# Four picked tiles a batch in two float32r halves, their one-hots written in bf16 and widened by ScalarE

**Profile.** How to read it: one execution, slowest core, us unless ns; L and a number is a source line. 1 busy time by engine, 2 the same in 40 slices (tenths; PEclk the granted TensorE clock), 3 DMA queues, 4 the chain that set the end, 5 groups by cost and what they waited for, 6 DMA issues and landing times.

```text
span 6830.6 us, 108443 instructions
## 1 busy us (share of the span) xinstructions
PE 5921.2 (87%) x36722; PEld 4390.8 (64%) x36722; DVE 5161.8 (76%) x20494; ACT 2077.3 (30%) x3328; POOL 3198.8 (47%) x3174
## 2 busy tenths in 40 slices
PE   6999989999998888499999999984399999999983
PEld 5999978788776664266666666653266566666652
DVE  7999974788884335588778788867487787888867
ACT  3555544544554443111111111122111111111111
POOL 1121100000000002777777777764777777777773
PEclk9999999999999999699999999997699999999996
DMA  4333268787889992354554545552254545555553
GB/s 150 123 134 130 122 227 270 232 270 254 276 291 234 228 214 64 100 137 124 131 130 123 136 122 134 134 140 57 70 136 120 132 119 134 127 130 137 128 137 87
DMA packets 1152143, 1049.05 MB, mean 154 GB/s; under 512 B 465989, under 2 KB 1003029, under 8 KB 1147390
## 3 DMA queue, kind: packets, MB, share of 16 engines
q1 hardware_dynamic: 1049798, 824.47, 41.7%
q0 software_dynamic: 101776, 218.50, 13.3%
q10 hardware_dynamic: 72, 0.03, 0.0%
HBM read 586.73 MB, written 356.33 MB: 138 GB/s over the span
## 4 chain that ended last, share of the span: by engine, by line
POOL 43%; PE 22%; issue 16%; DVE 10%; DMA 7%; ACT 2%; SPq 0%; POOLq 0%; DVEq 0%; ACTq 0%
POOL arena L968 40%; PE PS L1364 14%; DMA arena<-counts 5%; PE PS L1292 4%; DVE arena L1827 4%; DVE arena L1829 2%; POOL arena L976 2%; ACT turned_pieces L1096 1%; PE PS L1391 1%; POOL segment_terms L949 1%; PE PS L1492 0%; PE PS L1485 0%; POOL arena L954 0%; PE PS L1463 0%; PE PS L1402 0%
## 5 line engine op out<-in xcount | busy, mean ns | idle before, releaser
L968 POOL DMA_INDIRECT arena<-table,arena x2844 | 2755.7, 969 | 866.7 <-issue 866.7
L1602 PE MATMUL PS<-X,arena 128*128 128x396 bf16 x8742 | 1521.3, 330 | 0.0
L1602 PEld LDWEIGHTS PS<-X,arena 128*128 128x128 bf16 x8742 | 848.3, 97 | 615.9 <-issue 3.7
L1364 PE MATMUL PS<-count_pieces,node_halves 128*128 128x512 f32 (+1 forms) x4704 | 1090.1, 389 | 31.2 <-ACT count_pieces L1038 15.7
L2293 DVE TENSOR_SCALAR arena<-shift 128x128 bf16<-128x128 bf16 x9212 | 1028.3, 215 | 3.2
L1364 PEld LDWEIGHTS PS<-count_pieces,node_halves 128*128 128x128 f32 x4704 | 861.4, 190 | 205.7 <-ACT count_pieces L1038 21.3
L1602 PE MATMUL PS<-arena 128*128 128x396 bf16 x5076 | 900.9, 330 | 0.0
L1589 PE MATMUL PS<-arena 128*128 128x132 f32 x6252 | 871.7, 299 | 19.4 <-ACT arena L1197 13.2
L1589 PEld LDWEIGHTS PS<-arena 128*128 128x128 f32 x6252 | 811.9, 204 | 72.0 <-ACT arena L1197 25.8
L1292 PE MATMUL PS<-arena 128*128 128x49 bf16 x7936 | 805.2, 278 | 23.9 <-DVE arena L1829 21.8
L1292 PEld LDWEIGHTS PS<-arena 128*128 128x128 bf16 x7936 | 777.1, 150 | 55.0 <-issue 45.5
(11 more groups left out here) (405 smaller groups left out, 4727.8 us busy)
## 6 DMA issues: line engine op xcount, KB each, us to landing
arena<-counts SPq DMA_DIRECT2D x315, 896.0 KB, 4.8
segment_sums<-arena SPq DMA_DIRECT2D x96, 2176.0 KB
counts<-arena SPq DMA_DIRECT2D x31, 3136.0 KB, 9.4
arena<-table,arena POOLq DMA_INDIRECT x2844
arena<-score_planes SPq DMA_DIRECT2D x98, 128.0 KB
vec<-edge_rows SPq DMA_DIRECT2D x188, 64.0 KB
arena<-counts SPq DMA_DIRECT2D x21, 448.0 KB, 3.3
arena<-table SPq DMA_DIRECT2D x2, 3332.0 KB
```

The costliest lines, as they stand in the source:

```text
L968: g_.indirect_dma_start(out=ring[n % RING][:, i, :], out_offset=None, in_=table_d[j][:, :], in_offset=bass.IndirectOffsetOnAxis(ap=other[: ...
L1364: last = t_.matmul(PS[:, 2 + g % 2, 0:w].rearrange("p (u r) -> p u r", r=CK), X2[:, blk, t, :], PC[:, n % 3, 0:units(g), b, :], start=(blk ...
L1602: last = t_.matmul(PS[:, 6 + p % 2, 0:SPLIT * SW], spots[p % 2][:, b, :], parts_of(b).rearrange("p t f -> p (t f)"), start=(b == 0), stop= ...
```

**Timings so far.**

- median of 3 executions: 6858.8 us (6853.3 to 6937.12)
- profiled execution: 6832.39 us, span 6830.6 us
- busy, of the span: PE 87%, VectorE 76%, ScalarE 30%, GpSimd 47%
- chain that ended last: GpSimd 43%, PE 22%, issue 16%, VectorE 10%, DMA 7%, ScalarE 2%
- 3000 to 3400 us, a stretch of the first attention layer: PE 372.42, VectorE 326.77, ScalarE 72.03, GpSimd 303.38 us busy; granted clock 0.99

**Computes.**

```python
xw = (x @ W).reshape(n, H, FH)                      # n = 6250, H = 4, FH = 32
al_s = jnp.einsum('nhf,hf->nh', xw, a_src)
al_d = jnp.einsum('nhf,hf->nh', xw, a_dst)
e = jax.nn.leaky_relu(al_s[src] + al_d[dst], NEG_SLOPE)
m = jax.ops.segment_max(e, dst, num_segments=n)
ee = jnp.exp(e - m[dst])
den = jax.ops.segment_sum(ee, dst, num_segments=n)
alpha = ee / den[dst]
out = jax.ops.segment_sum(alpha[:, :, None] * xw[src], dst, num_segments=n)
```

**Modification.** In batches 0 to 47 four tiles are picked, together: the one-hots of all four tiles (512 edges) against one block of nodes are one bf16 write of VectorE into a staging buffer of two slots, each slot three blocks; ScalarE casts a slot to float32r into one of three slots; TensorE takes the table's block, split into two float32r halves, as the stationary operand and streams the 512 columns, twice a block, into one bank. The result lies by feature. ScalarE copies it out, four small products turn it back (and make the scores with it), and ScalarE copies them into the ring. The casts are spread between ScalarE's other work of the batch before. TensorE does the segment sums of batch n-1 ahead of the scores of batch n. The two pauses of GpSimd within a batch are gone. One-hots and weighing on VectorE are interleaved in quarters.

```diff
-    SLOTS_OF_PICKS = 2
-    PAUSES = (10, 20)
+    PICKS = 4
+    SPOT_GROUP = 3
+    SPOT_SLOTS = 3
+    STAGES = 2
+    SPOT_GROUPS = -(-NB // SPOT_GROUP)
+    AHEAD_OF_SCORES = 2
+    AHEAD_OF_WEIGHTS = 5
...
-        PA = 31
-        parts3 = (X[:, :, :].rearrange("p b f -> p (b f)")[:, 0:PA * 198].bitcast(bf16).rearrange("p (b t f) -> p b t f", t=SPLIT, f=SW),
-                  AR(28168, (NB - PA) * 198).bitcast(bf16).rearrange("p (b t f) -> p b t f", t=SPLIT, f=SW))
-        spots = [AR(13056 + 3136 * t, 3136).bitcast(bf16).rearrange("p (b e) -> p b e", e=P) for t in range(SLOTS_OF_PICKS)]
-        work3 = [AR(21488 + 924 * t, 924).rearrange("p (b f) -> p b f", f=SW) for t in range(2)]
-
-        def parts_of(b):
-            return parts3[b >= PA][:, b - PA * (b >= PA), :, :]
-
-
-        PARTED = [slice(b, min(b + 7, hi)) for lo, hi in ((0, PA), (PA, NB)) for b in range(lo, hi, 7)]
-
-        def parted(blk):
-            home = blk.start >= PA
-            return parts3[home][:, blk.start - PA * home:blk.stop - PA * home, :, :]
...
-                        if k >= RING and i in PAUSES:
-
-                            pool.wait_ge(s["pick_used"], picked_ahead(j, k - 1) + PAUSES.index(i) + 1)
...
-                for blk in PARTED:
-                    c_.activation(parted(blk)[:, :, 0, :], TAB[:, blk, 0:SW], ACT.Copy).then_inc(s["part_hi"], 1)
-                for c, blk in enumerate(PARTED):
-                    act.wait_ge(s["rest"], part_count(j, c + 1))
-                    c_.activation(parted(blk)[:, :, 1, :], work3[c % 2][:, 0:blk.stop - blk.start, :], ACT.Copy)\
-                      .then_inc(s["part_mid"], 1)
-
-                def take_sums(n):
-                    for b in range(2):
-                        need(act, f"sums_stored{b}", 16 * stores_ahead(n, b))
-                        need(act, f"far_in{b}", 16 * ((n + 1 - b) // 2))
-                    for g in range(0, tiles_of(n), PER_BANK):
-                        m = sums_to(n) + g // PER_BANK
+                for blk in HALVED_ROWS:
+                    c_.activation(halves_of(blk, 0), TAB[:, blk, 0:D], ACT.Copy).then_inc(s["part_hi"], 1)
+
+                def cast_spots(i, groups):
+                    for u in groups:
+                        if not cast_by_scalar(u):
+                            continue
+                        act.wait_ge(s["pick_hot"], group_no(i, u) + 1)
+                        need(act, "pick_used", group_no(i, u) + 1 - SPOT_SLOTS)
+                        lo, hi = (f(i, u, spot_blocks(u)[0]) for f in (slot_of, stage_of))
+                        w = len(spot_blocks(u))
+                        c_.activation(spots[:, lo:lo + w, :], staged[:, hi:hi + w, :], ACT.Copy).then_inc(s["spot_cast"], 1)
+
+                def take_sums(n, groups):
+                    if groups.start == 0:
+                        for b in range(2):
+                            need(act, f"sums_stored{b}", 16 * stores_ahead(n, b))
+                            need(act, f"far_in{b}", 16 * ((n + 1 - b) // 2))
+                    for u in groups:
+                        g = PER_BANK * u
+                        m = sums_to(n) + u
                         width = min(PER_BANK, tiles_of(n) - g)
                         act.wait_ge(s["seg_sums"], m + 1)
                         c_.activation(out_rows[:, g:g + width, 0:SW],
                                       PS[:, 4 + m % 2, 0:width * SW].rearrange("p (t f) -> p t f", f=SW), ACT.Copy)\
                           .then_inc(s["sums_taken"], 1)
 
+                cast_spots(pick_batch(j, 0), range(0, SPOT_GROUPS))
                 for k in range(BATCHES):
                     n = BATCHES * j + k
-                    if k == BATCHES - 1:
-                        take_sums(n - 1)
+                    i = pick_batch(j, k)
+                    if picked(k):
+                        act.wait_ge(s["pick_used"], group_no(i + 1, 0))
+                        need(act, "picks_back", i)
+                        c_.activation(by_feature, PS[:, 6, :], ACT.Copy).then_inc(s["picks_copied"], 1)
+                    ahead = picked(k + 1)
+                    for x in range(2):
+                        if k > 0:
+                            take_sums(n - 1, range(3 * x, 3 * x + 3))
+                        if ahead:
+                            cast_spots(i + 1, range(x, x + 1))
+                    if k > 0:
+                        take_sums(n - 1, range(6, GPB))
+                    if picked(k):
+                        act.wait_ge(s["picks_back"], i + 1)
+                        c_.activation(ring[n % RING][:, BT - PICKS:BT - 1, 0:SW],
+                                      PS[:, 7, 0:3 * SW].rearrange("p (t f) -> p t f", f=SW), ACT.Copy).then_inc(s["rows_picked"], 1)
+                        c_.activation(ring[n % RING][:, BT - 1, 0:SW], PS[:, 1, P:P + SW], ACT.Copy).then_inc(s["rows_picked"], 1)
                     act.wait_ge(s[f"rows_in_{n % RING}"], 16 * rows_through(n))
-                    need(act, "rows_picked", picked_ahead(j, k + 1))
+                    if picked(k):
+                        act.wait_ge(s["rows_picked"], 2 * (i + 1))
                     need(act, "scores_turned", n)
                     c_.activation(lined.rearrange("p (h g) -> p g h", h=H), ring[n % RING][:, :, D:SW], ACT.Copy)\
                       .then_inc(s["scores_lined"], 1)
-                    if 0 < k < BATCHES - 1:
-                        take_sums(n - 1)
+                    if ahead:
+                        cast_spots(i + 1, range(AHEAD_OF_SCORES, AHEAD_OF_WEIGHTS))
                     need(act, "weights_turned", n)
                     act.wait_ge(s["logits"], n + 1)
                     c_.activation(weight, logit, ACT.Exp).then_inc(s["weights"], 1)
@@ -1221,8 +1260,10 @@
                     act.wait_ge(s["tops_turned"], n + 1)
                     c_.activation(out_rows[:, :, SW:RW], PS[:, 1, 0:H * BT].rearrange("p (h t) -> p t h", h=H), ACT.Copy)\
                       .then_inc(s["tops_in"], 1)
+                    if ahead:
+                        cast_spots(i + 1, range(AHEAD_OF_WEIGHTS, SPOT_GROUPS))
...
-            def pick_rows(j, k):
-
-                if k == 1:
-                    pe.wait_ge(s["parts_ready"], 3 * NMG + part_count(j, len(PARTED)))
-                for t in range(picks(k)):
-                    p = picked_ahead(j, k) + t
-                    need(pe, "rows_picked", p - 1)
-                    pe.wait_ge(s["pick_hot"], p + 1)
-                    for b in range(NB):
-                        last = t_.matmul(PS[:, 6 + p % 2, 0:SPLIT * SW], spots[p % 2][:, b, :], parts_of(b).rearrange("p t f -> p (t f)"),
-                                         start=(b == 0), stop=(b == NB - 1))
+            def pick_rows(j, k, groups):
+
+                i = pick_batch(j, k)
+                if groups.start == 0:
+                    need(pe, "picks_copied", i)
+                    if k == 0:
+                        pe.wait_ge(s["parts_ready"], 3 * NMG + len(HALVED_ROWS) * (j + 1))
+                for u in groups:
+                    if cast_by_scalar(u):
+                        pe.wait_ge(s["spot_cast"], cast_no(i, u) + 1)
+                    else:
+                        pe.wait_ge(s["pick_hot"], group_no(i, u) + 1)
+                    for b in spot_blocks(u):
+                        for t in range(HALF):
+                            last = t_.matmul(PS[:, 6, :], half_of(b, t), spots[:, slot_of(i, u, b), :], start=(b == 0 and t == 0),
+                                             stop=(b == NB - 1 and t == HALF - 1))
                     last.then_inc(s["pick_used"], 1)
+
+            def turn_picks(i):
+                pe.wait_ge(s["picks_copied"], i + 1)
+                need(pe, "rows_picked", 2 * i)
+                for t in range(PICKS):
+                    at = PS[:, 7, t * SW:(t + 1) * SW] if t < 3 else PS[:, 1, P:P + SW]
+                    last = t_.matmul(at, by_feature[:, t * P:(t + 1) * P], turn_back, start=True, stop=True)
+                last.then_inc(s["picks_back"], 1)
 
...
+                pick_rows(j, 0, range(0, SPOT_GROUPS))
                 for k in range(BATCHES):
                     n = BATCHES * j + k
-
-                    if k == BATCHES - 1:
+                    ahead = picked(k + 1)
+                    if k > 0:
                         segment_sums(n - 1)
+                    if picked(k):
+                        turn_picks(pick_batch(j, k))
+                    if ahead:
+                        pick_rows(j, k + 1, range(0, AHEAD_OF_SCORES))
                     turn_scores(n)
-                    if 0 < k < BATCHES - 1:
-                        segment_sums(n - 1)
+                    if ahead:
+                        pick_rows(j, k + 1, range(AHEAD_OF_SCORES, AHEAD_OF_WEIGHTS))
                     turn_weights(n)
-                    if k + 1 < BATCHES:
-                        pick_rows(j, k + 1)
+                    if ahead:
```

(196 more changed lines are left out.)

26 lines of the change are left out of this document (6 added, 20 removed).

**Effect.** The kernel now needs 5.1% more time.

The kernel became slower: 7229.78 us (median of 4, 7220.4 to 7237.03) against 6862.96 us, ratio 1.0509, 95% interval 1.0434 to 1.0584. Run again later, beside the kernel before, it took 7239.49 us against 6799.54 us, ratio 1.0653 (1.0635 to 1.0671).

A forecast was written before the change was run, and what follows sets the result against it. ScalarE was to replace GpSimd as the limit: 47 loops x 37.3 us plus about 67 us make 1820 us a layer against 1803; less 5 us of preparation, 2 x (17 - 5) = +24 us gives 6885 us, range 6790 to 7020.

The forecast's parts named there:

- 102 gathers go, 130 us off the chain: GpSimd, attention layers: TensorE picks 192 instead of 141 tiles a layer, removing 102 gathers of 1.27 us, 130 us.
- The floor of 35.3 us a batch: GpSimd alone could run a batch of 28 gathers at 1.26 us in 35.3 us.
- ScalarE replaces GpSimd as the limit: Attention layers: ScalarE, nearly idle before, sets a loop of about 37.3 us; about 1820 us a layer against 1803.
- ScalarE waits 1.4 us for the last products and 1.8 us in the middle, I add the loop up to 37.3 us: ScalarE's work can't slide freely: waits before copying picks out and for logits and turned weights; loop about 37.3 us.
- some 33: ScalarE's work a batch in us: 24.4 of casts, eleven sum copies of 0.50 and 3 of other copies.
- 98 products at 0.239 us: TensorE runs 98 products of 512 columns a batch at 0.239 us each, 23.4 us.
- The casts themselves: ScalarE widens all one-hots: 16 casts of 1.490 us and a small one of 0.6 us, 24.4 us a batch.
- a handshake lost at every cast: 0.15 us on each of 17 casts: loop 39.9 us, kernel 7125 us; slower by over 2% had chance 0.26.

The follow-up runs named there:

- the last run: Changed kernel with the copy of the maxima behind four more casts and VectorE writing groups 0, 1 and 5 without a cast: 6733.12 us, ratio 0.9902 to the kernel before.

**Why the prediction was wrong.**

The forecast was 6885 us, and the kernel took 7230 us. The main cause, stated outright: ScalarE's copy of the segment maxima waits for a store of 10.24 us and stands, in ScalarE's order, ahead of twelve of its seventeen casts. In a typical batch ScalarE stops for 3.1 us, TensorE idles 5.0 us for lack of one-hots (on average 129.0 / 38 = 3.4 and 201.7 / 38 = 5.3 us), its granted clock drops from 1.00 to 0.50 in that gap, and its next 18 products take 6.6 us instead of 4.4. The batch takes 41.7 us instead of the 37.3 us forecast. With this copy alone moved behind four more casts the kernel took 6896 us, with a batch of 38.1 us; with the wait kept and TensorE fed unused products in the gap it took 7065 us. A version that ran beside these two and kept both the wait and the gap took 7238 us, so the two gains are 341 and 172 us.

- "102 gathers go, 130 us off the chain": they went (2844 to 2742), and the time didn't, as GpSimd was no longer the limit; it idled for 212.6 us of 1500 waiting for segment sums. With that copy moved and three groups written by VectorE without a cast, GpSimd sets the end again, at 36.2 us a batch against 37.0, and the kernel gains 66 us and not 130; a gather there took 1.29 us with its issue instead of 1.27, which is some 44 us of the missing 64. The floor of 35.3 us a batch was also set too low: 28 gathers at the 0.969 + 0.305 us of the kernel before are 35.7 us.
- "ScalarE replaces GpSimd as the limit": right in kind. ScalarE's place in the chain was the trouble, though not by load: it is busy 1087.47 of 1500 us in the loop (72%), and 368 us less of casts (three groups behind the wait written by VectorE instead) left the time at 7238 us.
- "ScalarE waits 1.4 us for the last products and 1.8 us in the middle, I add the loop up to 37.3 us": this is the step that failed. It left out the wait for the store. ScalarE's waits in the trace of the kernel before had it, 10.9 us a batch; it read as harmless idle time of an engine with 30% load. The prediction filled that idle time with casts as if it lay anywhere, while the copy that waits stood in front of them. With that wait out of the way the loop was 38.1 us on average. Its batches with TensorE at full clock took 37.2 us, as forecast; in 40 of 92 the clock still fell in a gap of 2.4 to 2.8 us, and they took 39.0 us, which makes the 0.8 us. That the total held at full clock is in part luck: in one such batch of 37.44 us ScalarE worked 29.94 us, not some 33, and waited 7.5 us, not the 4.3 us that are left of 37.3. The two waits that the sum named, for the last products and in the middle, measured 2.6 and 1.7 us in the changed kernel (99.6 / 39 and (47.7 + 15.5) / 38).
- "98 products at 0.239 us": right at full clock (0.236 us), but in the changed kernel a batch has 18 products (0.37 us each) that run at least in part at half of it. The prediction left the clock out of its sum.
- The casts themselves were well sized: 2237.4 / 96 = 23.3 us a batch against 24.4. The Trainium skill's page "ScalarE: Activation LUTs", section "What ACT_TABLE_LOAD costs", gives 186 ns + 0.833 ns a column for an instruction with immediate scale and bias, and an overlap of about 93 ns back to back; by that rule seven casts of 1536 columns and one of 512 are an estimated 10.2 us. The trace agrees: these eight took 10.24 us.
- A slower end was foreseen as a handshake lost at every cast. It didn't come: the casts run nearly back to back, eight in 10.24 us once the copy was moved. One wait a batch did most of it, not seventeen.

That an instruction at the head of ScalarE's order holds everything behind it is seen in the 3.1 us for which the casts stand behind the copy; the Trainium skill, "PSUM — Partial Sum Buffer", section "Engine vs sequencer instructions", says that ScalarE's queue is strictly first in, first out, and the trace agrees. Of the clock, the Trainium skill's page "TensorE: Matmul & The Clock Gate", section "What's actually happening", says that half rate is the default and activity releases it; the granted clock of 0.58, 0.50 and 0.69 in and behind the gap, against 1.00 where TensorE was fed, agrees.

**What to carry to other kernels.**

Before giving work to an engine that looks idle, list its waits in the trace in order and ask for each which of the new work stands behind it. A harmless wait of an idle engine becomes the limit once that engine feeds the busiest one; here one copy moved a few instructions later was worth 341 us. Judge by several batches, not by one: with the copy moved, 52 of 92 batches kept the full clock and 40 did not. When casts or copies feed TensorE, a gap there can cost twice, once for itself and once for the clock behind it.

**What the runs showed of the hardware.**

- A gap of 5.0 us took TensorE's granted clock from 1.00 to 0.50, and it was at 1.00 again some 5 us after work resumed. Gaps of 2.4 to 2.8 us, with the copy moved, cost the clock in some batches and not in others: behind two gaps of 2.70 us the same 18 products took 4.39 us at a granted clock of 1.00 and 7.26 us at 0.50 in their first 2 us. Twenty unused products in the gap of the changed kernel gave back 172 us net.
- A one-hot block of 512 columns costs VectorE 0.252 us in bf16 (1183.4 / 4704) and 0.371 us straight in float32r (320.9 us for 864 of them, in the last run). The bf16 way saves VectorE 0.12 us a block and costs ScalarE 23.3 / 49 = 0.48 us; VectorE was busy 64% of the span.
- Back-to-back gathers on GpSimd took 0.985 us in the version limited by them, against 0.969 us in the kernel before, with 28 to a batch instead of 29; why was not looked into.
